# A state-space block and sparse attention on one core: the stages around the scan without GpSimd, and attention joined with its output projection

**Profiler page.** The page is one execution under the profiler, slowest core; times in us unless marked ns, Lnnn a source line. Parts: engine busy times, 40 slices in busy tenths (PEclk is TensorE's granted clock), DMA queues, the critical chain, the costliest instruction groups (busy, mean ns, idle before and its releaser), DMA issues. The chain is left out here.

```text
span 4291.6 us, 71739 instructions
## 1 busy us (share of the span) xinstructions
PE 3871.7 (90%) x25872; PEld 3187.6 (74%) x25872; DVE 3481.1 (81%) x4361; ACT 2842.7 (66%) x5749; POOL 2474.4 (58%) x662
## 2 busy tenths in 40 slices
PE   4689999999999857799999999998699987989999
PEld 2279999999999732799999999997455555446666
DVE  6789999999999657899999999997577544664443
ACT  2689999999999526899999999996111123123332
POOL 2179999999999521699999999996000000000000
PEclk7789999999999977899999999999799999999999
DMA  2112222222222201122222222222100000010000
GB/s 67 44 49 54 54 58 55 54 56 57 54 54 57 67 19 44 42 57 54 54 58 55 54 55 58 54 54 74 44 1 1 1 11 1 0 39 11 10 10 10
DMA packets 107319, 177.24 MB, mean 41 GB/s; under 512 B 9360, under 2 KB 31504, under 8 KB 107152
## 3 DMA queue, kind: packets, MB, share of 16 engines
q1 hardware_dynamic: 107152, 175.44, 16.1%
HBM read 161.78 MB, written 13.63 MB: 41 GB/s over the span
## 5 line engine op out<-in xcount | busy, mean ns | idle before, releaser
L889 DVE TENSOR_TENSOR_SCAN hst<-dA,hlast,dBu 128x512 f32<-128x512 f32 x2048 | 2431.9, 1260 | 13.0 <-PE dBu L778 9.1
L869 POOL TENSOR_TENSOR hc<-hst,cbc 128x2048 f32<-128x2048 f32 x512 | 2333.5, 4558 | 128.4 <-DVE hst L889 125.1
L831 ACT ACTIVATE dA<-xd,a_neg 128x512 f32<-128x512 f32 x2048 | 1306.3, 711 | 0.0
L778 PE MATMUL dBu<-dg,duT 128*128 128x128 f32 x8192 | 1252.6, 276 | 0.0
L778 PEld LDWEIGHTS dBu<-dg,duT 128*128 128x128 f32 x8192 | 1079.3, 192 | 0.0
L786 PE MATMUL yT<-ident,hc 128*128 128x128 f32 x8192 | 978.8, 273 | 8.4 <-POOL hc L869 8.4
L786 PEld LDWEIGHTS yT<-ident,hc 128*128 128x128 f32 x8192 | 911.7, 141 | 9.3 <-POOL hc L869 9.3
L776 PE MATMUL dBu<-ident,dBT 128*128 128x128 f32 x4096 | 812.4, 280 | 78.7 <-DVE hst L889 51.2
L823 ACT ACTIVATE dBT<-duT,bT 128x512 f32<-128x512 f32 x1024 | 685.0, 717 | 130.6 <-PE dBu L778 129.8
L776 PEld LDWEIGHTS dBu<-ident,dBT 128*128 128x128 f32 x4096 | 490.2, 141 | 177.0 <-DVE hst L889 166.2
L1090 PE MATMUL psq<-wq,n1T 128*128 128x384 f32 x1024 | 348.9, 491 | 6.0 <-DVE q_acc L1245 5.6
(11 more groups left out here) (235 smaller groups left out, 2816.3 us busy)
## 6 DMA issues: line engine op xcount, KB each, us to landing
cbc<-c_dram SPq DMA_DIRECT2D x256, 512.0 KB, 4.9
u_dram<-u SPq DMA_DIRECT2D x8, 1024.0 KB, 4.5
ur<-u_dram SPq DMA_DIRECT2D x8, 1024.0 KB, 6.9
resid<-in_x SPq DMA_DIRECT2D x8, 512.0 KB, 7.5
w<-in_w SPq DMA_DIRECT2D x4, 1024.0 KB, 9.3
out<-resid SPq DMA_DIRECT2D x8, 512.0 KB, 2.9
wq<-in_qkv SPq DMA_DIRECT2D x6, 512.0 KB, 7.6
wmod<-in_wmod SPq DMA_DIRECT2D x1, 1536.0 KB, 6.7
```

Source lines behind the costliest of these rows:

```text
L778: last = nc.tensor.matmul(dst, duT[:, c * TPC + i, cols], dg[q][:, i - NC, :], start=True, stop=True)
L831: nc.scalar.activation(dA[k % 2][:, m, :], xd[:, m, c * BANK:(c + 1) * BANK], ACT.Exp, scale=a_neg[:, m, n:n + 1]).then_inc(s_dA, 1)
L869: nc.gpsimd.tensor_tensor(hc[w][:], hst[k % HR][:], cbc[r][:, w, :].unsqueeze(1) .to_broadcast([P, ND, BANK]), ALU.mult).then_inc(s_hc, 1)
L889: nc.vector.tensor_tensor_scan(hst[k % HR][:, m, :], dA[q][:, m, :], dBu[f][:, j, :], hlast[:, m, n:n + 1], ALU.mult, ALU.add).then_inc(s_ ...
```

**Starting point.**

| what | value |
|---|---|
| profiled execution | 4293.42 us, span 4291.6 us |
| busy: PE / VectorE / ScalarE / GpSimd | 3871.7 / 3481.1 / 2842.7 / 2474.4 us |
| ahead of the scan, first batch, 33 to 224 us | VectorE busy 150.03, PE 104.28, ScalarE 101.52, GpSimd 38.31 us; PE clock 0.70 |
| ahead of the scan, second batch, 1545 to 1740 us | VectorE busy 150.23, PE 106.20, ScalarE 102.80, GpSimd 39.42 us; PE clock 0.69 |
| scan, first batch, 224 to 1485 us | VectorE busy 1220.68, PE 1207.95 us |
| after the scan, first batch, 1485 to 1545 us | PE busy 49.53, VectorE 20.64 us |
| attention, 3464 to 3670 us | PE busy 168.30, VectorE 96.47, ScalarE 71.46 us; PE clock 0.93 |
| output projection, 3670 to 3810 us | PE busy 126.05, VectorE 111.45, ScalarE 9.60 us; PE clock 0.99 |

**Task.**

```python
# x: [2, 2048, 256] f32;  sa, ca, ga, sb, cb, gb: six vectors of 256 per batch, ga and gb at least 0.25 in size
h = _layernorm(x) * (1 + ca) + sa
x = x + ga * mamba(h)
h = _layernorm(x) * (1 + cb) + sb
x = x + gb * ffn(h)

def mamba(x):
    xn = _rmsnorm(x, norm_w)
    xm, z = jnp.split(xn @ W_in.T, 2, axis=-1)              # 512 channels each
    u = silu(conv(xm, conv_w, 4 taps, causal) + conv_b)
    dt, Bm, Cm = jnp.split(u @ W_x.T, [64, 128], axis=-1)
    delta = softplus(dt @ W_dt.T + b_dt)
    y = selective_scan(u, delta, -exp(A_log), Bm, Cm, Dp)   # 64 states per channel, over 2048 steps
    return (y * silu(z)) @ W_out.T + x

def ffn(x):
    n1 = layernorm(x); rw = gating(n1)                      # 8 experts
    q, k, v = (einsum('btc,ech,bte->bth', n1, w, rw) for w in (q_proj, k_proj, v_proj))   # h = 128
    attn = softmax(causal(q @ k.T * scale)) @ v
    hs = x + einsum('bth,ehc,bte->btc', attn, o_proj, rw)
    n2 = layernorm(hs); rw2 = gating(n2)
    inter = gelu(einsum('btc,eci->btei', n2, w1))
    return hs + einsum('btei,eic,bte->btc', inter, w2, rw2)
```

**Change tried.** Ahead of the scan: VectorE makes `u * delta`; `ga * h` is left to the block after the scan, which makes `h` anew; the normalised tiles get 8 buffers instead of 4; softplus units 0 and 1 are placed ahead of convolution chunk 3, and ScalarE's and PE's orders are interleaved to match; the softplus products have a ring of 2 PSUM pairs instead of 4. After the scan: VectorE adds in the residual, the skip of chunk c+1 is placed ahead of the end of chunk c, and `zs` has two buffers. Attention and output projection are one block, unrolled over 32 rows: row i's scores, row i-1's weights and values, and row i-2's projection alternate; GpSimd's copies of the queries and of the attention tiles are gone, ScalarE copies all turned weights, and the weights `wp` are awaited at its start.

```diff
-                    nb = [ex[0][:, p * C:(p + 1) * C] for p in range(TPC)]
+                    NBR = 2 * TPC
+                    nb = [ex[p // TPC][:, p % TPC * C:(p % TPC + 1) * C] for p in range(NBR)]
-                    ring = [ps_x, ps_i, ps_d, ps_t]
+                    ring = [ps_x, ps_i]
...
                     @block.tensor
                         turn_normed(0)
+                        turn_normed(1)
                         pe.wait_ge(s_w, 16 * 3)
-                        for c in range(CH):
-                            in_products(c)
-                            if c + 1 < CH:
-                                turn_normed(c + 1)
+                        in_products(0)
+                        turn_normed(2)
+                        in_products(1)
+                        turn_normed(3)
+                        in_products(2)
                         x_products(0)
-                        x_products(1)
                         turn_b(0)
                         delta_products(0)
+                        in_products(3)
                         delta_products(1)
+                        x_products(1)
...
                     @block.scalar
+                        def soften(v):
...
+                            for i in range(NQ):
...
+                                if i == 1 and v >= 2:
+                                    keep_du(v - 2)
+                                if i == 2 and v % 2 == 0 and v < NV - 2:
+                                    keep_x(v // 2 + 1)
+                                    keep_b(v // 2 + 1)
...
+                        keep_in(2)
                         silu(0)
+                        keep_x(0)
+                        keep_b(0)
+                        keep_in(3)
                         silu(1)
+                        soften(0)
+                        soften(1)
                         silu(2)
+                        soften(2)
+                        soften(3)
                         silu(3)
+                        for v in range(4, NV):
+                            soften(v)
...
                     @block.vector
-                        for c in range(CH):
-                            convolve(c)
-                        dve.wait_ge(s_gt, CH)
-                        for v in range(NV):
-                            c, m0, x, delta, _ = unit(v)
+                        def soften(v):
+                            c, m0, x, delta, part = unit(v)
...
+                            dve.wait_ge(s_us[c], 16)
+                            dve.wait_ge(s_d, (v + 1) * (NQ + 1))
+                            nc.vector.tensor_tensor(part, part, delta, ALU.mult).then_inc(s_du, 1)
+                        convolve(0)
+                        convolve(1)
+                        convolve(2)
+                        soften(0)
+                        soften(1)
+                        convolve(3)
+                        for v in range(2, NV):
+                            soften(v)
-                    @block.gpsimd
-                        for c in range(CH):
...
-                            nc.gpsimd.tensor_tensor(gated[:]..., h[c % HR][:]..., mod[:, b, GA, :]..., ALU.mult)
-                            nc.gpsimd.tensor_tensor(rows, rows, gated[:], ALU.add).then_inc(s_gt, 1)
-                        for v in range(NV):
-                            nc.gpsimd.tensor_tensor(part, part, delta, ALU.mult).then_inc(s_du, 1)

 # after the scan, VectorE
+                        modulate(0)
+                        skip_u(0)
+                        gate(0)
                         for c in range(CH):
+                            if c + 1 < CH:
+                                skip_u(c + 1)
+                            add_h(c)
+                            if c + 1 < CH:
+                                gate(c + 1)
+                            add_gated(c)
+                            if c + 1 < CH:
+                                modulate(c + 1)

 # attention and projection, PE
+                        pe.wait_ge(s_mask, 4)
+                        pe.wait_ge(s_wp, 16)
+                        for i in range(NTA + 2):
+                            if i < NTA:
+                                scores(i)
+                            if i >= 2:
+                                turn_output(i - 2)
+                            count = len(groups[i - 1]) if 1 <= i <= NTA else 0
+                            for c in range(max(count, NP)):
+                                if c < count:
+                                    turn_weights(i - 1, c)
+                                if i >= 2 and c < NP:
+                                    project(i - 2, c)
+                            if count:
+                                weighted_values(i - 1)
 # ScalarE
+                        for i in range(NTA + 2):
+                            if i >= 2:
+                                keep_output(i - 2)
+                            count = len(groups[i - 1]) if 1 <= i <= NTA else 0
+                            if count:
+                                keep_weights(i - 1, 0)
+                            if i < NTA:
+                                exponents(i)
+                            for c in range(1, count):
+                                keep_weights(i - 1, c)
 # VectorE
+                        for i in range(NTA + 2):
+                            if i < NTA:
+                                softmax_bias(i)
+                            if i >= 2:
+                                for n in range(NP):
+                                    combine(i - 2, n)
+                            if 1 <= i <= NTA:
+                                inverse_sum(i - 1)
+                                scale_output(i - 1)
```

More of the change, by code:

```diff
@@ L314, in adaln_mamba_moe @@
                     HR = len(h)
-                    nb = [ex[0][:, p * C:(p + 1) * C] for p in range(TPC)]
-                    c_out = [ex[1][0:NS, p * BANK:(p + 1) * BANK] for p in range(2)]
-                    gated = poly
+                    NBR = 2 * TPC
+                    nb = [ex[p // TPC][:, p % TPC * C:(p % TPC + 1) * C] for p in range(NBR)]
+                    c_out = [duT[0:NS, NT - 2 + p, :] for p in range(2)]
                     ps_t = psum(ph, f"ps_t{b}", [P, 2, BANK])
@@ L431, in turn_du @@
                         def turn_du(v):
-                            c, m0, x, _, _ = unit(v)
+                            c, m0, _, _, _ = unit(v)
                             pe.wait_ge(s_du, v + 1)
+                            if v == 0:
+                                pe.wait_ge(s_cp, NT)
+                            else:
+                                pe.wait_ge(s_tuc, v)
                             for j in range(TPC):
@@ L522, in keep_du @@
[L522 to L525, removed]
+                            c, m0, _, _, _ = unit(v)
+                            act.wait_ge(s_tu, v + 1)
+                            if c == CH - 1:
+                                for i in range(CH):
+                                    act.wait_ge(s_cs[i], 16)
@@ L537, in _ @@
                         rms_root(3)
+                        keep_normed(1)
                         keep_in(0)
-                        for c in range(1, CH):
-                            keep_normed(c)
-                            keep_in(c)
+                        keep_normed(2)
+                        keep_in(1)
+                        keep_normed(3)
+                        keep_in(2)
                         silu(0)
+                        keep_x(0)
+                        keep_b(0)
@@ L553, in _ @@
-                        keep_b(3)
-                        for v in range(NV):
[L555 to L580, removed]
@@ L701, in _ @@
                             nc.vector.tensor_tensor(delta, delta, two(poly[:]), ALU.add).then_inc(s_d, 1)
-                    @block.gpsimd
-                    def _(pool):
-                        for c in range(CH):
[L706 to L712, removed]
-                                                    ALU.mult).then_inc(s_g1, 1)
-                            pool.wait_ge(s_g1, c + 1)
-                            nc.gpsimd.tensor_tensor(rows, rows, gated[:], ALU.add).then_inc(s_gt, 1)
-                        for v in range(NV):
-                            c, _, _, delta, part = unit(v)
-                            pool.wait_ge(s_us[c], 16)
-                            pool.wait_ge(s_d, (v + 1) * (NQ + 1))
-                            nc.gpsimd.tensor_tensor(part, part, delta, ALU.mult).then_inc(s_du, 1)
+                            dve.wait_ge(s_us[c], 16)
[9 more added lines that the diff above has]
+                            soften(v)
                 early.close()
@@ L900, in adaln_mamba_moe @@
                     ur = [sb(ph, f"ur{b}_{p}", [P, ND, BANK]) for p in range(2)]
-                    zs = sb(ph, f"zs{b}", [P, ND, BANK])
+                    zs = [sb(ph, f"zs{b}_{p}", [P, ND, BANK]) for p in range(2)]
```

(140 more changed lines are left out.)

253 lines of the change are left out of this document (96 added, 157 removed).

**Outcome.** New time over old: 0.9818, so faster.

The changed kernel takes 4216.06 us (median of 4 runs, 4213.63 to 4219.89) against 4294.36 us (4 runs, 4292.79 to 4296.62): a ratio of 0.9818, 95% interval 0.9801 to 0.9835, 78 us less. The profiled execution has a span of 4211.8 us, 79.8 us less than before.

The account below looks back on a forecast made before the run. Stages follow one another; the two scans, some 1260 us each, stay, and VectorE sets the end ahead of them. Gains of 48, 5 and 10 us sum to 63 us: 4230 us, range 4197 to 4260.

Parts of the forecast that it names:

- Ahead of the scan, 48 us foretold: Stage before the scan, where VectorE sets the end: 24 us gained per batch, 48 in all.
- 36 us a batch of removable time: Ahead of the scan: idle time before softplus (19.88 us) and waits for turned tiles go, about 36 us per batch.
- gave 12 back for ScalarE: Ahead of the scan: softplus unit 0 waits while ScalarE keeps chunk 3's input and makes two silus, 12 us per batch.
- modulations of 7.89 us beside GpSimd: Ahead of the scan: four VectorE modulations take 7.89 us beside GpSimd's additions; mentioned without a gain of their own.
- VectorE's waits for turned tiles: Ahead of the scan: the change removes these waits, of which one is 7.20 us.
- Softplus units cost the same: Ahead of the scan, VectorE: delta multiplication adds about 1.2 us a unit, first product falls from 2.34 to about 1.2.
- After the scan, 5 us foretold: Stage after the scan: VectorE's added work fits its idle time, earlier skips help PE, longer tail costs little; 5 us gained.
- Attention and projection, 10 us foretold: Joined attention and projection block, mostly PE work: one barrier and one stall between batches fewer; 10 us gained.
- each long row loses 1.5 us: Joined block: third group's transposes wait for ScalarE's copy behind the next row's exponentials, about 1.5 us per long row.
- Shorter rows: Joined block: short rows hide the projection's waits, about 2 us each.
- The wait for the weights at the start: Start of the joined block: a wait for weights is added, counted within the 10 us gain without its own size.
- The strongest way to the other side: ScalarE's order costs the 16 longest rows 5 us each and softplus loses its gain: 4310 us; slower given 0.03.

**Why the prediction was right, and which of its terms were wrong.**

The prediction said 4230 us, 63 us less; it is 4216.06, 78 us less and inside the stated range. The main cause of the gain is that GpSimd no longer works beside VectorE ahead of the scan. Beside it four of VectorE's modulations took 7.89 us; alone they take 1.67. Putting its product and addition back into the changed kernel, with all else as changed, cost 32 us, nearly all of it in that stage (15.0 and 16.9 us a batch). Leaving them out of the kernel before gained 27 us, 24.8 of it there. The second cause is the joining of attention and projection: with the two old blocks back the kernel took 19.4 us more, at 4235.42 us. The rest is what the other changes ahead of the scan are worth together (6.3 and 6.5 us a batch), and the stage after the scan, 6.6 and 6.0 us in the profiled run.

- **Ahead of the scan, 48 us foretold, 44.8 measured: nearly the right size from a wrong split, which is luck.** The prediction counted 36 us a batch of removable time, 19.88 of it the idle time before softplus and the rest not listed, and gave 12 back for ScalarE. The idle time was hardly removed: 15.82 us remain, because the first softplus unit hangs on silu, the products with `W_x` and the input of chunk 3, one after another on PE and ScalarE. New waits at the fifth of the eight units (1.94, 0.38 and 2.88 us) take the difference back. With convolution chunk 3 moved back ahead of softplus on VectorE, the stage was 2.6 us a batch *shorter*. What the prediction mentioned without a price, modulations of 7.89 us beside GpSimd, belongs to the larger part: of the 21.3 and 23.4 us a batch, 15.0 and 16.9 go when GpSimd's work is put back. From the first statistics to the first convolution's adds VectorE needs 37.98 us instead of 61.37, and with GpSimd's work put back 53.29; the other 8 us of that stretch come from the earlier turning and the tile buffers, and only part of them reaches the end of the stage.
- **VectorE's waits for turned tiles**, normalised tiles whose buffers come free when PE has transposed them (7.20 us in one place), were real and worth little by themselves. Four buffers instead of eight brought a wait of 6.83 us back and left the time the same. Four buffers and the old turning order together cost 3.2 and 4.1 us a batch. A wait counts only if no later wait takes it up, and here one of 15.82 us followed.
- **Softplus units cost the same**: right, within 0.2 us. They follow each other every 9.03 us (8.83 before): 1.23 us more for the multiplication, 1.1 less for the first product, which no longer runs beside GpSimd. VectorE's end is also nearer to the scan, 8.41 us ahead of it instead of 10.89.
- **After the scan, 5 us foretold, 12.6 measured**: the direction was right, the size was not, and no run took this part back alone. The reason given, idle time on VectorE and earlier skips for PE, fits the trace: VectorE takes in the products 0.88 us after it is free instead of waiting 8.01 us, and a chunk takes 15.5 us instead of 17.2. The prediction looked at this stage from 1485 us on and counted what came earlier to the scan, but the last scan ends at 1453. The size also hangs on the granted clock. In the changed kernel and the five variants that keep this stage, seven passes through it took 87.0 to 87.2 us at a clock of 0.92, and five took 89.8 to 90.5 at 0.87 or 0.88; where both passes were of the longer kind, about 7 us of the gain were left.
- **Attention and projection, 10 us foretold, 21.5 measured: this is the term that was mis-sized, and the step is that each long row loses 1.5 us.** The wait it rests on exists: in 14 of the 16 rows that have a third group of tiles PE waits for a copy that ScalarE makes behind the next row's exponentials, 0.77 us in the shortest and 1.66 in the longest, 17.2 us in all. But these rows do not lose 1.5 us. The last four of a batch take 52.98 us, and 37.65 + 4 x 3.88 = 53.17 us before, where a pair of tiles came every 7.77 us in the projection; the four ahead of them take 40.7 instead of 42.9. The prediction counted the new wait and forgot the ones that go: PE waited 0.25 and 0.90 us for copies in the longest row before, and up to 0.42 us for each pair's turned output. The prediction does not write out how many rows it multiplied by; for 16 rows the loss would be 24 us, and the two traces show some 5 us gained. Shorter rows were sized too high the other way: seven of the second batch gain 0.4 to 1.6 us each, where about 2 were foretold. The wait for the weights at the start costs 4.0 us (7.13 us to the first scores instead of 3.11), and 7.6 us are gained between the batches.
- **The strongest way to the other side**, 5 us lost on each of the 16 longest rows and the softplus gain eaten by alternating silu and exponentials, did not come: the three longest rows of a batch lose 0.2 to 0.3 us each. When ScalarE changes from exponentials to silu and back it loads a function table each time, 1.28 us; two such loads stand ahead of the fifth softplus unit and can make up part of its 5.2 us of waiting.

These rows show what went with the stall between the batches: PE in the kernel before, then stretches around the same rows of the kernel before and the kernel after (length, busy time of PE, weight loads, VectorE, ScalarE and GpSimd, granted clock, DMA).

```profile
3574.72 1.22 PE L1358 MATMUL pss<-kT,qs 128*128 x2 [6.37 <-ACT pb L1411]
```

```profile
3560.80:3592.00 31.20, 20.43 (x99) 14.27 (x97) 10.05 (x36) 5.57 (x16) 1.48 (x5) 0.73 0.00 1
```

```profile
3554.80:3585.40 30.60, 27.68 (x116) 14.36 (x115) 19.97 (x53) 6.68 (x19) 0.00 (x0) 1.00 0.00 1
```

Before, PE idled 6.37 us there and the granted clock over the next rows was 0.73 in the mean, between the levels of 1.2 and 2.4 GHz; after, projection fills the gap and the clock stays at 1.00.

Left open: what each single reordering of PE and ScalarE is worth ahead of the scan was not tried, and neither was the whole old order of softplus on all engines; only VectorE's was. No run put the multiplication by delta back on GpSimd or the old stage after the scan back, so what these are worth is read from the traces alone.

**What to carry to other kernels.**

When two engines work on the same data at once, look for instructions of one shape whose longest is several times their median, and price the contention before any reordering: with GpSimd's work gone, VectorE was busy for 14.5 us less in a stage although it had taken over eight of GpSimd's multiplications. Price idle time only after following what ends the next wait; here a wait of 7 us was free because one of 15 us followed. When two stages are joined, subtract the waits that vanish as carefully as the ones that appear are added.

**What the runs showed of the hardware.**

With GpSimd's work put back, VectorE instructions with two operands in SBUF were not slowed in proportion but held for about one GpSimd instruction: 481 ns became up to 2566 ns next to instructions of 2.34 us, and four modulations took 7.89 us during three GpSimd instructions of 7.1 us together. The Trainium skill, in "SBUF — State Buffer", says that a VectorE instruction with two SBUF inputs contends with a GpSimd instruction that reads SBUF (section "Who interferes with whom"), and that the second to issue is blocked until the first ends (section "Summary: rules for kernel authors"). The trace agrees: the excess of 2.09 us is close to one GpSimd instruction of 2.34 us. A small instruction with one operand was held there too: 2.31 us for a scaling of 128x4 elements that takes 0.17 us in the changed kernel. GpSimd was held as well, 5.28 us for an instruction that takes 2.34 otherwise.

The granted clock in the stage after the scan differed where the stage's code is the same. With GpSimd's work put back ahead of the scan, it was 0.92 in the first batch and 0.87 in the second of one execution, and the stage took 87.01 and 90.51 us. At the end of the stage the clock was 1.00 in the changed kernel and 0.75 with convolution chunk 3 moved, and the stage was 2.8 us longer a batch with the latter.
